# Sigmoid from its own table, in batches of five pairs, in a ring of ten pairs

### Which function is being tuned?

```python
def batch_norm(x, gamma, beta):
    mu, var = x.mean(axis=0), x.var(axis=0)
    return gamma * (x - mu) * jax.lax.rsqrt(var + EPS) + beta

def _L0_gnn_ref(atom_in_fea, nbr_fea, edge_src, edge_dst, ...):
        atom_src = atom_in_fea[edge_src]
        atom_dst = atom_in_fea[edge_dst]
        total = jnp.concatenate([atom_src, atom_dst, nbr_fea], axis=1)
        total = batch_norm(total @ W_full + b_full, bn1_g, bn1_b)
        filter_fea, core_fea = jnp.split(total, 2, axis=1)
        nbr_msg = jax.nn.sigmoid(filter_fea) * jax.nn.softplus(core_fea)
        atom_update = jax.ops.segment_sum(nbr_msg, edge_dst, num_segments=atom_in_fea.shape[0])
        return jax.nn.softplus(atom_in_fea + batch_norm(atom_update, bn2_g, bn2_b))

def _L1_gnn_ref(x, edge_index, edge_attr, return_attention_weights, W, b):
        n = x.shape[0]
        src, dst = (edge_index[0], edge_index[1])
        deg = jax.ops.segment_sum(jnp.ones_like(src, dtype=x.dtype), dst, num_segments=n)
        dis = jnp.where(deg > 0, jax.lax.rsqrt(jnp.maximum(deg, 1)), jnp.zeros_like(deg))
        norm = dis[src] * dis[dst]
        h = x @ W
        msg = h[src] * norm[:, None]
        out = jax.ops.segment_sum(msg, dst, num_segments=n) + b
        return out

    edge_index = jnp.stack([src, dst])
    h = jnp.maximum(_layernorm(x, axis=-1), 0.0)
    x = x + _L0_gnn_ref(h, edge_attr_64, src, dst, L0_gnn_W_full, L0_gnn_b_full, L0_gnn_bn1_g, L0_gnn_bn1_b, L0_gnn_bn2_g, L0_gnn_bn2_b)
    h = jnp.maximum(_layernorm(x, axis=-1), 0.0)
    x = x + _L1_gnn_ref(h, edge_index, edge_weight, 0, L1_gnn_W, L1_gnn_b)
    return x
```

### Which lines change?

The totals are stored in DRAM as one row of 8 KB for each pair and partition, by two transfers per group, and a pair is loaded by one transfer. In SBUF a ring holds ten pairs. ScalarE works in batches of five pairs, two or three pairs to a call: the sigmoid from the sigmoid table, then the exponential and the logarithm of the softplus from the other table, and the order of the two is turned round in every second batch. All three, and the product on GpSimd, are written in place in the ring. The load of a pair waits for the transposes ten pairs before. The one-hot is 32 wide, with a base of its own for each half group, so a group has two additions into `agg`; the places of all edges are computed once ahead of the pass. The loops of the pass are unrolled. The tiles `X` and `H` are freed after the first stage, and loaded again (`X2`, `H2`) at the start of the node stage.

```diff
-    total_d = nc.dram_tensor("total_d", (D, NG * GROUP), fp32).ap()
+    total_d = nc.dram_tensor("total_d", ((PAIRS + 1) * P, 2 * GROUP), fp32).ap()
...
-        X = sb("X", [NP, NT, F])
-        H = sb("H", [NP, NT, F])
...
+            X, H = sb("X", [NP, NT, F], fp32, st), sb("H", [NP, NT, F], fp32, st)
...
-                        a.dma_start(total_d[:, ds(g * GROUP, GROUP)], tot[:, u, :]).then_inc(tot_out[u], 16)
+                        rows = total_d[ds(i * P, P), :].rearrange("(h f) c -> f h c", h=2)
+                        for part in range(2):
+                            a.dma_start(rows[:, :, part * GROUP + u * HALF:part * GROUP + (u + 1) * HALF],
+                                        tot[part * F:(part + 1) * F, u, :].rearrange("f (h e) -> f h e", h=2)).then_inc(tot_out[u], 16)
...
-        W2 = [P, 2, 2, HALF]
+        RING, BATCH = 10, 5
+        assert PAIRS % RING == 0 and RING == 2 * BATCH
         pairs_of_totals = ExitStack()
-        Ft, Ct = sb("Ft", W2, fp32, pairs_of_totals), sb("Ct", W2, fp32, pairs_of_totals)
-        total_in = [sem(f"total_in{b}") for b in range(2)]
-
-        def load_totals(sp, b, k, nu):
-            for tile, f0 in ((Ft, 0), (Ct, F)):
-                for h in range(2):
-                    from_ = total_d[f0:f0 + F, ds(k * (2 * GROUP), nu * GROUP)].rearrange("f (u h e) -> f h u e", u=nu, h=2)
-                    sp.dma_start(tile[h * F:(h + 1) * F, b, 0:nu, :], from_[:, h, :, :]).then_inc(total_in[b], 16)
+        ring = sb("ring", [P, RING, 2, 2, HALF], fp32, pairs_of_totals)
+        total_in = [sem(f"total_in{r}") for r in range(RING)]
+
+        def load_totals(sp, r, k, nu):
+            from_ = total_d[ds(k * P, P), :].rearrange("p (t u e) -> p t u e", t=2, u=2)
+            sp.dma_start(ring[:, r, :, 0:nu, :], from_[:, :, 0:nu, :]).then_inc(total_in[r], 16)
...
-                    for k in range(2):
+                    for k in range(RING):
...
-                    step(7, nc.vector.tensor_scalar(aff[0:F, 0:2], aff[0:F, 0:2], -1.0, None, ALU.mult))
-                    step(8, nc.vector.tensor_scalar(aff[:, 2:3], aff[:, 1:2], -1.0, CAP, ALU.mult, ALU.add))
+                    step(7, nc.vector.tensor_scalar(aff[:, 2:3], aff[:, 1:2], -1.0, CAP, ALU.mult, ALU.add))
...
-            low = sb("low", [P, 2, 2, 2, HALF], fp32, st)
-            low_f, low_c = low[:, :, 0, :, :], low[:, :, 1, :, :]
-            y = sb("y", W2, fp32, st)
-            logs = sb("logs", [P, 2, 2, 2, HALF], fp32, st)
-            sig, soft = logs[:, :, 0, :, :], logs[:, :, 1, :, :]
-            msg_t = sb("msg_t", W2, fp32, st)
+            over = sb("over", [P, 2, HALF], fp32, st)
+            ps_s = [psum(f"ps_s{q}", [F + 1, 2, WINH], st) for q in range(4)]
+            rel_all = sb("rel_all", [P, NG, 2, 4], fp32, st)
+            hot2 = sb("hot2", [P, 2, 2, SLOTS, WINH], fp32, st)
...
+            def batches(eng, parts, unrolled):
+
+                longest = max(lag for _, lag in parts)
+
+                def straight(steps):
+                    for k in steps:
+                        for fn, lag in parts:
+                            if 0 <= k - lag <= PAIRS:
+                                fn(k - lag, (k - lag) % RING, (k - lag) // RING, k - lag == PAIRS)
+
+                if unrolled:
+                    straight(range(PAIRS + 1 + longest))
+                    return
+                assert longest < RING
+                straight(range(RING))
+                with eng.Fori(1, PAIRS // RING) as j:
+                    for r in range(RING):
+                        for fn, lag in parts:
+                            q = (r - lag) % RING
+                            fn(RING * j + (r - lag), q, j + (r - lag - q) // RING, False)
+                straight(range(PAIRS, PAIRS + 1 + longest))
...
+                    def load(k, r, n, last):
+                        if not late(k, RING):
                             return
...
+                        sp.wait_ge(msg_ps, 2 * k - 2 * RING + 2)
                         settle(sp)
...
+                        load_totals(sp, r, k, 1 if last else 2)
...
+                    def by_edge(k, r, n, last):
+                        b = r % 2
+                        for u in range(1 if last else 2):
+                            v.wait_ge(msg_ps, 2 * k + u + 1)
+                            nc.vector.tensor_copy(msg[:, 2 * b + u, :, 0:F].rearrange("p (h c) f -> p c h f", h=2),
+                                                  ps_m[2 * b + u][:, :, :].rearrange("p c (h f) -> p c h f", h=2)).then_inc(msg_sb, 1)
+
+                    def hots(k, r, n, last):
+                        nu = 1 if last else 2
+                        if late(k, 2):
+                            v.wait_ge(summed, 2 * k - 2)
+                        nc.vector.tensor_tensor(hot2[:, r % 2, 0:nu, :, :].rearrange("p u s w -> p (u s) w"),
+                                                iota_w[:, 0:WINH].unsqueeze(1).to_broadcast([P, nu * SLOTS, WINH]),
+                                                rel_all[:, ds(2 * k, nu), :, :].rearrange("p u h s -> p (u h s)").unsqueeze(2).to_broadcast([P, nu * SLOTS, WINH]),
+                                                ALU.is_equal).then_inc(hots_r, 1)
+
+                    def adds(k, r, n, last):
+                        for u in range(1 if last else 2):
+                            firsts = [v.value_load(base_i[0:1, ds(4 * k + 2 * u + h, 1)], min_val=0, max_val=N - 1) for h in range(2)]
+                            for h, first in enumerate(firsts):
+                                q = 4 * k + 2 * u + h
+                                if h == 0:
+                                    v.wait_ge(summed, 2 * k + u + 1)
+                                if late(q, 1):
+                                    v.wait_ge(added, q)
+                                window = agg[0:F + 1, ds(first, WINH)]
+                                nc.vector.tensor_tensor(window, window, ps_s[2 * (r % 2) + u][:, h, :], ALU.add).then_inc(added, 1)
...
+                            nc.vector.tensor_tensor(rel_all[:, :, :, :], dst_at[:, :, :].rearrange("p g (h s) -> p g h s", h=2),
+                                                    base_bc[:, :, :].unsqueeze(3).to_broadcast([P, NG, 2, 4]), ALU.subtract).then_inc(rels, 1)
+                            v.wait_ge(rels, 1)
+                        parts = [(by_edge, 1), (all_windows, 1)] if general else [(hots, 1), (by_edge, 1), (adds, 2)]
+                        batches(v, ([(softplus_wide, 0)] if wide else []) + parts, not general and not wide)
...
-                    def exps(n, b, k, last):
-                        a.wait_ge(total_in[b], 64 * n + 64)
-                        a.wait_ge(ln_f, k + 1)
-                        nc.scalar.activation(low_f[:, b, 0:nu, :], Ft[:, b, 0:nu, :], ACT.Exp, bias=filt[:, 1:2],
-                                             scale=filt[:, 0:1]).then_inc(exp_f, 1)
-                        nc.scalar.activation(low_c[:, b, 0:nu, :], Ct[:, b, 0:nu, :], ACT.Exp, bias=core[:, 1:2],
-                                             scale=core[:, 0:1]).then_inc(exp_c, 1)
-
-                    def both_logs(n, b, k, last):
-                        nu = 1 if last else 2
-                        a.wait_ge(exp_f, k + 3)
-                        a.wait_ge(exp_c, k + 3)
-                        a.wait_ge(msg_t_r, k + 1)
-                        nc.scalar.activation(logs[:, b, :, 0:nu, :], low[:, b, :, 0:nu, :], ACT.Ln, bias=1.0).then_inc(ln_f, 1)
-
-                    def sigmoid(n, b, k, last):
-                        nu = 1 if last else 2
-                        a.wait_ge(ln_f, k + 3)
-                        nc.scalar.activation(sig[:, b, 0:nu, :], sig[:, b, 0:nu, :], ACT.Exp, scale=-1.0).then_inc(sig_r, 1)
...
+                    def batch(k, n):
+                        members = [(k, 2), (k + 2, BATCH - 2)]
+                        return members + ([(PAIRS, 1)] if k + BATCH == PAIRS else [])
+
+                    def place(part, k, count):
+                        if k == PAIRS:
+                            return ring[:, k % RING, part, 0:1, :]
+                        return ring[:, k % RING:k % RING + count, part, :, :]
+
+                    def arrived(k, count):
+                        for q in range(k, k + count):
+                            a.wait_ge(total_in[q % RING], 16 * (q // RING) + 16)
+
+                    def sigmoids(members):
+                        a.preload_act_table_set("sigmoid_and_others")
+                        for k, count in members:
+                            arrived(k, count)
+                            at = place(0, k, count)
+                            nc.scalar.activation(at, at, ACT.Sigmoid, bias=filt[:, 1:2], scale=filt[:, 0:1]).then_inc(sig_r, count)
+
+                    def softplus(members):
+                        for k, count in members:
+                            arrived(k, count)
```

(151 more changed lines are left out.)

127 lines of the change are left out of this document (28 added, 99 removed).

### What does the profiler show before the change?

One profiled execution on the slowest core, in us unless ns is written; L12 is line 12 of the kernel. 1 busy time (PEld: TensorE's weight loads), 2 busy tenths in 40 slices (PEclk: granted clock), 3 DMA queues, 4 the chain that ended last, 5 costly groups with the idle time before them and its releaser, 6 DMA issues. The chain is left out here.

```text
span 1622.5 us, 29405 instructions
## 1 busy us (share of the span) xinstructions
PE 1326.1 (82%) x5915; PEld 660.6 (41%) x5915; DVE 1137.5 (70%) x3261; ACT 760.4 (47%) x1071; POOL 946.9 (58%) x877
## 2 busy tenths in 40 slices
PE   1499989999999999999999989997367676740899
PEld 1333333333333333333333333332156565630566
DVE  7157767777776676777667766775488999867783
ACT  0134333344343343443344334443499999923462
POOL 5377777777777777777777777775044444420000
PEclk9999989999998999999999989998588989865798
DMA  1344545555554554555455544453388888701000
GB/s 53 84 127 129 133 115 133 128 131 133 132 132 112 132 133 128 132 133 132 115 129 133 133 126 125 124 132 97 93 208 208 211 210 209 182 3 40 3 8 11
DMA packets 253117, 195.94 MB, mean 121 GB/s; under 512 B 186342, under 2 KB 194189, under 8 KB 253091
## 3 DMA queue, kind: packets, MB, share of 16 engines
q1 hardware_dynamic: 212691, 116.15, 31.6%
q10 hardware_dynamic: 14544, 52.96, 8.3%
q0 software_dynamic: 25856, 26.53, 7.8%
HBM read 138.54 MB, written 56.99 MB: 121 GB/s over the span
## 5 line engine op out<-in xcount | busy, mean ns | idle before, releaser
L437 POOL DMA_INDIRECT Z<-h_tab,idx x808 | 800.1, 990 | 273.8 <-issue 259.8
L580 PE MATMUL ps_tot<-hot_t,B_win 64*128 64x512 f32 x404 | 388.2, 1092 | 0.0
L471 DVE TENSOR_SCALAR hot_key<-iota_key,key 128x800 bf16<-128x800 int16 x808 | 361.3, 447 | 0.0
L617 PE MATMUL ps_cnt<-hot_key,hot_lo 128*128 128x416 bf16 (+1 forms) x1616 | 332.5, 366 | 0.0
L617 PEld LDWEIGHTS ps_cnt<-hot_key,hot_lo 128*128 128x128 bf16 x1616 | 163.3, 106 | 301.8 <-issue 203.6
L543 ACT ACTIVATE ZT<-ps_z 128x512 f32<-128x512 f32 x202 | 110.2, 594 | 369.1 <-PE ps_z L587 369.1
L592 PE MATMUL ps_tot<-ZT,w_edge 128*128 128x512 f32 x404 | 208.7, 641 | 39.2 <-ACT ZT L543 37.2
L550 ACT ACTIVATE count<-ps_cnt 128x416 f32 (+1 forms) x404 | 183.7, 509 | 102.3 <-DVE ps_cnt L483 90.0
L470 DVE TENSOR_SCALAR hot_lo<-iota_lo,lo_f 128x128 bf16<-128x128 int16 x808 | 224.0, 277 | 2.0
L558 ACT ACTIVATE tot<-ps_tot 128x512 f32<-128x512 f32 x202 | 120.7, 598 | 214.5 <-PE ps_tot L580 214.5
L498 DVE BATCH_NORM_STATS2 stats<-tot 128x512 f32 (+1 forms) x200 | 137.7, 689 | 111.8 <-ACT tot L558 110.8
(11 more groups left out here) (167 smaller groups left out, 1049.8 us busy)
## 6 DMA issues: line engine op xcount, KB each, us to landing
total_d<-tot ACTq DMA_DIRECT2D x101, 512.0 KB
Z<-in_edge_attr SPq DMA_DIRECT2D x201, 128.0 KB
d_row<-in_dst SPq DMA_DIRECT2D x100, 256.0 KB, 4.1
Ft<-total_d SPq DMA_DIRECT2D x100, 256.0 KB, 3.9
Ct<-total_d SPq DMA_DIRECT2D x100, 256.0 KB, 4.6
Z<-h_tab,idx POOLq DMA_INDIRECT x808
B_win<-b_tab SPq DMA_DIRECT2D x101, 32.0 KB
idx<-in_src SPq DMA_DIRECT2D x100, 4.0 KB
```

The lines of the kernel that those rows point to most:

```text
L437: pool.indirect_dma_start(Z[:, u, s, 0:F], None, h_tab[:, :], bass.IndirectOffsetOnAxis(ap=idx[:, u, s:s + 1], axis=0)).then_inc(gathered[ ...
L471: done = nc.vector.tensor_scalar(hot_key[:, h, s, :], iota_key[:, :], key[:, u, 1, 4 * h + s:4 * h + s + 1], None, ALU.is_equal)
L580: return nc.tensor.matmul(ps_tot[h][:, :], B_win[:, place, :], edges, start=False, stop=stop)
L617: last = nc.tensor.matmul(ps_cnt[h][k][:, :, :], hot_lo[:, h, s, :], hot_key[:, h, s, a0 * WINH:b0 * WINH], start=(s == 0), stop=(s == 3))
```

### How fast was the old version?

| | |
|---|---|
| time, median of 3 runs | 1623.51 us (1621.12 to 1625.63) |
| span of the profiled execution | 1622.5 us |
| first pass, about | 60 to 1152 us |
| statistics and factors between the passes, about | 1152 to 1166 us |
| second pass, ScalarE from first to last | 1166.3 to 1422.2 us |
| last window added to `agg` | 1434.2 us |
| one load of a ScalarE table | 1.28 us |
| in the second pass, TensorE's granted clock | 0.93 to 0.95 |

### Did it help?

Change in run time: +1.1%.

The changed kernel took 1640.91 us (median of 4 runs, 1635.95 to 1653.71) against 1623.21 us (1621.12 to 1625.63): the ratio is 1.0112 (95% interval 1.0069 to 1.0155), about 18 us slower. The profiled execution took 1634.1 us; it was the fastest of the four.

The account below looks back on a forecast made before the run. VectorE was to bound the second pass at 4.1 to 4.6 us a pair against ScalarE's 5.0, saving 35 us; some 5 us for filling and 3 us at the node stage given back: 1596 us, between 1566 and 1616.

Parts of the forecast that it names:

- 35 us saved: Second pass: about 0.7 us less a pair against 5.0 us, on 50.5 pairs, saves 35 us.
- 5 us given back: Start of the second pass: a whole batch must be through ScalarE before the first product, costing some 5 us.
- The pace then goes to VectorE: Second pass: VectorE, already busy for 91 us of 100, replaces ScalarE as the engine that sets the pace.
- VectorE at 4.1 to 4.6 us a pair: Second pass: VectorE's work of 3.6 us a pair plus 0.5 to 1 us of waiting behind GpSimd.
- the 0.5 to 1 us of the forecast: Second pass: VectorE waits 0.5 to 1 us a pair behind GpSimd, which now works in bursts.
- The 3.6 us of work: VectorE per pair: one-hot 0.69 us, two copies of 0.65 to 0.69, four additions of 0.2 with gaps.
- a gap of 0.2 us: Second pass, VectorE: 0.2 us lie between dependent additions into the windows.
- Some 3 us at the node stage: Node stage: X and H are loaded again ahead of the small parameters, costing some 3 us.
- some 3.4 us each, as forecast: Second pass, ScalarE: sigmoid, exponential and logarithm cost about 3.4 us a pair, table loads some 0.3 us more.
- the transfers in rows of 8 KB did not bind: Second pass: rows of 8 KB should need less than the 0.88 DMA share of 2 KB pieces, so not bind.
- it should barely notice its smaller stores: First pass: bound by TensorE, so the smaller stores should hardly change its time.
- The way named for a slower end: Second pass: each one-hot waits out nearly a whole GpSimd product, 3.6 + 2.0 us a pair or more; about 1660 us; slower 0.10.

### Why was the prediction wrong?

The forecast was 1596 us, 27 us faster; the kernel became about 18 us slower, 1640.91 us against 1623.21. The main cause is TensorE's clock. With one-hots of 32 columns in place of 64, TensorE ran most of the second pass at 1.2 GHz (a granted clock of 0.50, where 1.00 is 2.4 GHz), busy for 60.00 us of 60 from 1240 to 1300 us and still not granted more, and needed 5.2 us for a pair: longer than the 5.0 us that ScalarE had needed before. What the change took from ScalarE, VectorE and the transfers was then idle time. Two kernels show it from both sides. The changed kernel with each one-hot streamed twice, 64 columns for TensorE and nothing else altered, had the clock back at 0.88 and took 1623.09 us, 18 us less (ratio to the kernel before 0.9986 instead of 1.0112). The kernel before with only 32 of the 64 columns multiplied, and none of the batches, had the clock at 0.50 and took 1641.97 us, ratio 1.0104. The lower clock is in every timed run and not only in the profiled ones: over the whole kernel it was 0.836 to 0.850 in the four runs of the changed kernel, and 0.887 to 0.903 in the ten with the one-hots streamed twice.

The clock is not all of it. The second pass was forecast some 30 us shorter (35 us saved, 5 us given back); it took 268.2 us in the profiled execution, where the kernel before took 267.9 us. With the one-hots streamed twice it took 251.8 us, so some 16 us of the 30 are the clock's; the rest is VectorE's, and the node stage lost more than forecast, both told below.

**"The pace then goes to VectorE."** This step failed. The prediction let VectorE follow ScalarE as the slowest engine; to TensorE it gave no cost in the second pass, and no reason for that. Before the change TensorE was busy for only 67 us of 100, but at a granted clock of 0.95, and the forecast holds only if that clock stays. At 2.4 GHz the 32 multiplications that the profile records for a pair took 2.05 us with 32 columns, hardly less than with 64 in the kernel before (start us, us, instruction):

```profile
1304.99 2.08 PE L813 MATMUL b_ps<-b_hot,msg 128*65 128x64 f32 x32
```

So halving the columns saved TensorE nothing; and at 1.2 GHz, to which the clock fell, they took 3.67 us, with 1.95 us for the transposes. The batches, with 19 us at the start in which TensorE waits for the first product, are not to blame: they were the same in the kernel with the one-hots streamed twice, where the clock was 0.88. The Trainium skill ("TensorE: Matmul & The Clock Gate", section "What's actually happening") says that the clock follows how busy TensorE has been lately. Read with the profile's busy time, this case does not agree: TensorE was busy for 100 us of 100 at a clock of 0.50 in the changed kernel with its small parameters loaded first. The profile's busy time says only that multiplications were under way, so the page may mean something else by it; no run here settles that.

**VectorE at 4.1 to 4.6 us a pair.** The size was nearly right, the terms were not. With the clock held up by streaming the one-hots twice, the second pass took 251.8 us, about 4.6 us a pair after VectorE's first copy of a product. The one-hot took 0.68 us alone and 1.29 us on average, so by this difference waiting behind GpSimd's product cost 0.6 us, within the 0.5 to 1 us of the forecast. The Trainium skill ("SBUF — State Buffer", section "SBUF: two separate sides") says that a VectorE instruction with two SBUF inputs and a GpSimd instruction that reads SBUF exclude each other for a whole instruction; the one-hots of 0.68 us with GpSimd idle and of up to 2.81 us beside its product agree. The 3.6 us of work were 4.0 us, because VectorE reads the places of two windows from memory before each pair of additions. No gap stands before the first two additions, whose reads can run beside the copies; before the second two 1.26 us stand open, where the forecast had a gap of 0.2 us. With the clock held up, the small parameters loaded first and the windows added at fixed places, so without any reads, a pair took VectorE 2.6 to 2.8 us and the kernel 1554.0 us, 59 us less than the same kernel with the reads; ScalarE, busy for 97 us of 100, then set the pace. In the kernel before, there were two reads a pair, and no such gap shows: 0.2 us lie between its two additions.

**"Some 3 us at the node stage."** The mechanism was right and the size was off: it was 10.5 us. The large tiles `H2` and `X2` are issued ahead of the second batch norm's small parameters, and these came only behind them, while VectorE stood waiting to work out that norm's factors. With the parameters issued first the addition of `H` came 20.7 us after the pass instead of 27.7, and with the clock held up the same edit took the kernel from 1623.09 us to 1612.75. Without the clock held up, the same edit gave no measurable change (1645.63 us): in its profile the second pass ran at 0.50 from end to end and took 282.3 us, where the changed kernel's profile had two stretches at 2.4 GHz and 268.2 us; such a difference is larger than the 7 us sought.

**What was right.** ScalarE fell from 100 to 70 us of 100, for about as many pairs (some 3.4 us each, as forecast); the transfers in rows of 8 KB did not bind (share 0.63 instead of 0.88); the first product came 6 us later (TensorE waited 19 us for it, before 13). For the first pass the forecast was that it should barely notice its smaller stores, and no loss can be told: the second pass began 2.3 us later in the profiled execution, and with the same first pass the profiles vary by 10 us. The way named for a slower end, one-hots that wait out nearly a whole product, is not what happened: they waited 0.6 us on average.

### What carries over to other kernels?

An engine's busy share is worth only what its clock is worth: before a change takes work from TensorE, cost the stage once more with its rows at 1.2 GHz, and treat that pace as a rival where the engine would become the slowest. After a change, read the granted clock of the stage before any wait; two kernels that differ in nothing but the columns streamed tell whether the clock is the cause. And count what an engine's sequencer does between its instructions, such as reading an address from memory: the profile shows it as idle time and may blame another engine that had long been done.

### What did the runs show of the hardware?

With 32 columns instead of 64, TensorE's granted clock was 0.50 while it was busy without a gap, in three kernels; less streamed work made the stage slower. It rose twice in the changed kernel's profile (0.93 from 1205 to 1210 us, 0.98 from 1325 to 1330 us) after stretches of 5.00 us busy in 5 at 0.50 that look like all the others; what let it rise there stays open. And two reads of a base on VectorE between dependent additions left 1.26 us open at either level of TensorE's clock; without the reads the four additions of a pair ran through in 0.90 us.
